# The output projection ahead of the next block's query projection on TensorE, in the second of two attentions

**Profile.** One profiled execution on the slowest core, in us unless ns is written; L12 is line 12 of the kernel. 1 busy time (PEld: TensorE's weight loads), 2 busy tenths in 40 slices (PEclk: granted clock), 3 DMA queues, 4 the chain that ended last, 5 costly groups with the idle time before them and its releaser, 6 DMA issues. The chain is left out here.

```text
span 810.1 us, 33669 instructions
## 1 busy us (share of the span) xinstructions
PE 702.5 (87%) x13537; PEld 525.0 (65%) x13537; DVE 643.9 (79%) x1669; ACT 521.3 (64%) x1037; POOL 539.2 (67%) x534
## 2 busy tenths in 40 slices
PE   7868999999998888988999999976899889989980
PEld 3556676676676666666667666754466566779870
DVE  6868898898998878989999998886699789437650
ACT  4655787787787776777778787862465347526540
POOL 5837787887887887787888888842100047737773
PEclk9989999999999999999999999995999999989995
DMA  8951000000000100000000013000000013356520
GB/s 226 311 131 33 2 0 0 0 0 0 0 0 3 30 20 18 17 15 17 26 16 15 15 28 106 2 2 2 0 1 1 1 55 128 119 158 175 160 86 15
DMA packets 46982, 39.17 MB, mean 48 GB/s; under 512 B 12507, under 2 KB 42661, under 8 KB 46909
## 3 DMA queue, kind: packets, MB, share of 16 engines
q1 hardware_dynamic: 42812, 28.69, 13.2%
q0 software_dynamic: 4096, 9.50, 3.4%
HBM read 20.22 MB, written 18.46 MB: 48 GB/s over the span
## 5 line engine op out<-in xcount | busy, mean ns | idle before, releaser
L900 POOL TENSOR_TENSOR logit<-logit,top 128x1024 f32<-128x1024 f32 x128 | 243.7, 1904 | 38.1 <-DVE top L744 37.9
L623 ACT ACTIVATE probT<-probT_ps 128x512 f32<-128x512 f32 x256 | 139.3, 595 | 90.2 <-PE probT_ps L465 89.3
L744 DVE TENSOR_REDUCE top<-logit 128x16 f32<-128x1024 f32 x128 | 156.0, 1219 | 3.3
L465 PE MATMUL probT_ps<-cst,logit 128*128 128x128 f32 x1024 | 141.5, 282 | 10.6 <-ACT logit L618 9.5
L465 PEld LDWEIGHTS probT_ps<-cst,logit 128*128 128x128 f32 x1024 | 112.8, 143 | 44.4 <-issue 35.6
L618 ACT ACTIVATE logit<-logit 128x1024 f32<-128x1024 f32 x128 | 135.8, 1061 | 0.9 <-POOL logit L900 0.9
L478 PEld LDWEIGHTS out_ps<-v_bd,probT 128*32 128x32 f32 x8192 | 83.8, 111 | 62.8 <-issue 46.0
L478 PE MATMUL out_ps<-v_bd,probT 128*32 128x18 f32 x8192 | 97.3, 187 | 19.8 <-ACT probT L623 8.2
L1148 POOL DMA_INDIRECT slots<-record,place_i x48 | 46.7, 974 | 89.2 <-DVE record L1467 77.0
L870 POOL TENSOR_SCALAR k_bd<-k_sb,cst 128x512 f32<-128x512 f32 x128 | 86.3, 693 | 2.6 <-issue 1.1
L452 PE MATMUL score_ps<-k_bd,q_sb 32*64 32x256 f32 x2048 | 76.5, 392 | 11.4 <-issue 7.3
(11 more groups left out here) (218 smaller groups left out, 1204.9 us busy)
## 6 DMA issues: line engine op xcount, KB each, us to landing
slots<-empty SPq DMA_DIRECT2D x1, 7224.0 KB, 33.3
dense_y<-slots SPq DMA_DIRECT2D x56, 129.0 KB, 2.5
ctx_in<-in_ctx SPq DMA_DIRECT2D x16, 256.0 KB, 2.8
w<-in_L_ffn_W SPq DMA_DIRECT2D x16, 128.0 KB, 2.6
out<-x_all SPq DMA_DIRECT2D x4, 256.0 KB, 2.9
out<-dense_y POOLq DMA_INDIRECT x56, 2.7
cst<-in_cst SPq DMA_DIRECT2D x1, 852.0 KB, 6.8
slots<-record,place_i POOLq DMA_INDIRECT x48, 2.6
```

The lines of the kernel that those rows point to most:

```text
L465: mm = pe.transpose(probT_ps[:, m, :], logit[2 * w + t][:, 2 * m:2 * m + 2, :], ident)
L623: act.activation(probT[t][:, 4 * half:4 * half + 4, :], probT_ps[:, 4 * half:4 * half + 4, :], ACT.Copy).then_inc(s_pTe, 1)
L744: dve.tensor_reduce(top[2 * w + t][:, :], logit[2 * w + t][:, :, :], AX.X, ALU.max).then_inc(s_top, 1)
L900: pool.tensor_tensor(logit[2 * w + t][:, :, :], logit[2 * w + t][:, :, :], top[2 * w + t][:, :].unsqueeze(2).to_broadcast([P, HEADS, SEQ]) ...
```

**Timings so far.**

| what | before |
|---|---|
| time, median of 3 runs | 809.47 us (808.07 to 811.16) |
| time of the profiled execution / its span | 812.02 us / 810.1 us |
| TensorE matmul busy, whole span | 702.5 us (87%) |
| VectorE busy, whole span | 643.9 us (79%) |
| ScalarE busy, whole span | 521.3 us (64%) |
| GpSimd busy, whole span | 539.2 us (67%) |
| cross attention, 383 to 502 us: TensorE / VectorE busy in each 17 us, mean | 15.47 / 15.70 us |
| the same: ScalarE / GpSimd | 13.40 / 14.26 us |
| granted TensorE clock in that stretch | 1.00 |

**Computes.**

```python
x = x + attention_self(layernorm(x))            # 16 heads of 8, causal, distance decay
x = x + attention_cross(ctx, layernorm(x))      # keys and values from ctx_1024, queries from x
x = x + experts(layernorm(x))                   # 8 experts, capacity T // 8, gelu

# attention_cross(kv, q): called with kv = ctx_1024, q = layernorm(x)
query  = (concat(q, sym) @ Wq + bq).reshape(B, S, H, D)
key_   = (concat(kv, sym) @ Wk + bk).reshape(B, S, H, D)
value  = (concat(kv, sym) @ Wv + bv).reshape(B, S, H, D)
logits = (einsum('bqhd,bkhd->bhqk', query, key_) + bias) / sqrt(D)
weights = softmax(where(mask, logits, finfo.min))
attn = einsum('bhqk,bkhd->bqhd', weights, value).reshape(B, S, F)
return attn @ Wo + bo
```

**Modification.** Where the step is even and the next block belongs to the cross attention (`near` is 1), the instructions of `project_out` are placed ahead of those of `project_q` in TensorE's program. In all other steps the order is as before.

```diff
-                    if near is not None:
-                        if h == 0:
-                            project_q(b + 1, near)
-                        else:
-                            project_v(b + 1, near)
-                    if not (first and u < 2):
-                        project_out(n - 2, (n - 2) // SELF if isinstance(n, int) else att)
+                    def add_up():
+                        if not (first and u < 2):
+                            project_out(n - 2, (n - 2) // SELF if isinstance(n, int) else att)
+
+                    if h == 0 and near:
+                        add_up()
+                        project_q(b + 1, near)
+                    else:
+                        if near is not None:
+                            if h == 0:
+                                project_q(b + 1, near)
+                            else:
+                                project_v(b + 1, near)
+                        add_up()
                     if started:
                         transpose_probs(n - 1, 1 - h, 1)
                         values(n - 1, 1 - h, 0, back, bpar)
```

**Estimate beforehand.** The prediction took the pace of the second attention to be set by a ring of work through VectorE. Gains of 0 to 0.05 us a block summed to 0 to 0.8 us over 16 blocks; forecast 809.0 us, range 805.0 to 811.5.

**After the run.** About level: a run takes 0.47% less time than it did.

The changed kernel takes 806.92 us (median of 10 runs, 804.21 to 809.05) against 811.13 us before on the same chips (median of 10, 808.07 to 812.42). The ratio is 0.9953, 95% interval 0.9936 to 0.9969: faster by 0.47%, some 3.8 us (the medians lie 4.2 us apart).

What follows compares the result with a forecast made beforehand.

Steps and rivals of the forecast that it cites:

- the likeliest case: Whole kernel: time within 0.5% of before, chance 0.77; slower by over 0.5% had 0.07.
- TensorE's idle time is filled: Start of each even step: most of the output projection's 0.61 us fits into TensorE's 0.85 us wait for the transposed context.
- The values are held by VectorE's residual addition: Even step: values start 0.15 us after the residual's end, 0.23 us after the transposes; earlier transposes only lengthen that wait.
- The sum: Even steps of the 16 blocks: net gain 0 to 0.05 us a block, 0 to 0.8 us over all.
- the ring that sets the pace: Second attention: the cycle of work that bounds the time, claimed to run through VectorE, the engine with least slack.
- the term: Forecast gain from the changed order: 0 to 0.05 us a block, 0 to 0.8 us over 16 blocks.
- The strongest way to a faster kernel: Even steps: transposes' end holds the values, 0.4 us a block, 6.4 us in all, 803 us; over 0.5% faster: chance 0.16.
- the rival: Values held by the transposes' end, not the residual: 6.4 us over 16 blocks; over 0.5% faster: chance 0.16.
- A later query projection that costs 2.4 us through ScalarE: Even steps: query projection delayed 0.15 us, reaching the ring through ScalarE; up to 812 us; over 0.5% slower: chance 0.07.

**Why the prediction was right in its time and wrong in its reason.**

The change acts once in each of 16 blocks, numbers 15 to 30; 15 to 17 and 30 are straight code, 18 to 29 a loop. The main cause of the measured 0.47%: in the straight blocks TensorE's own path set the pace, and the output projection moved into the 0.94 us in which TensorE had waited for the transposed context to be copied out of PSUM (its evacuation, by ScalarE). The order shortened TensorE's path by 0.45 us in such a block, and a pause of TensorE in the middle of the values got shorter too (0.91 to 0.46 us in block 16). With the changed order in these blocks alone the kernel took 808.5 us against 811.19 us (ratio 0.9967, 0.9948 to 0.9986). With two more matmuls behind the query projection, which make TensorE's path as long as before while VectorE's residual addition still comes early, it took 810.9 us (ratio 1.0012, 0.9991 to 1.0034), and the values of block 16 started 3.10 us after the evacuation of the context, as in the old order (3.11 us), and not 2.66 us.

The prediction was 809.0 us, in a range of 805.0 to 811.5 us, with no change beyond 0.5% as the likeliest case; the kernel took 806.92 us against 811.13 us. That it fell on the likeliest case is in part luck: the forecast gain was at most 0.8 us and the measured one some 3.8 us, and the ratio of 0.9953, with an interval down to 0.9936, lies just inside 0.5%.

- *TensorE's idle time is filled, the query projection starts 0.1 to 0.2 us later and the transposes some 0.4 us earlier.* The transposes came 0.39 us earlier in the block that was read, relative to the context's evacuation. The query projection came 0.06 us later (0.73 us after the evacuation began and not 0.67), less than forecast.
- *The values are held by VectorE's residual addition, which reads the same PSUM bank, so earlier transposes only lengthen that wait.* Right for the block that was read, one of the loop's steady rounds: the values started 3.35 us after the context's evacuation before and after, and the new 0.57 us of idle time named the residual as what ended it. Every second block of the loop gained 0.12 us, since there the values had followed the transposes directly. When VectorE's statistics of the finished blocks were left out (one run of either order), the same change was worth 0.34 us a block instead of 0.07 us, which shows what had hidden it.
- *The sum: 0 to 0.05 us a block, over all 16 blocks 0 to 0.8 us.* This step failed. It took one block from the middle of the loop for all sixteen, and with it the premise that the ring that sets the pace runs through VectorE. The nine blocks 21 to 29 gave 0.64 us together, close to the term. Blocks 15 to 17 gave 2.88 us, blocks 18 to 20 another 0.89 us, and block 30 with the end of the stretch 0.70 us, 5.1 us in all. Of these, 0.53 us in block 18 and 0.38 us behind block 30 are not shown to come from the order: with the changed order in the loop only, block 18 took 19.07 us (18.47 before), and the end of the stretch, from block 30's evacuation on, was as fast with the old order (38.75 us) as with the new one (38.72 us). Up to the even step of block 17 VectorE has no statistics of finished blocks to take (the first start at 312.4 us), and TensorE pauses in its straight code; so VectorE has slack there: in block 16 it waited 1.52 us for the values of the even step, where in the loop it waited 0.26 us.
- *The strongest way to a faster kernel: values held by the transposes, 0.4 us a block, 803 us in all.* This is what happened, in the straight blocks and in block 20 (16.34 to 15.99 us): the mechanism named as the rival was the true one there. The rival was treated as all or nothing, where it holds for some blocks and not for others.
- *A later query projection that costs 2.4 us through ScalarE.* Nothing of it showed: no block was slower in the changed kernel by more than 0.01 us.

What was not foreseen at all is the pause. In the three profiled executions with the old order in blocks 15 to 17 it summed to 3.03, 3.58 and 4.12 us over the three blocks, in the three with the changed order to 1.47, 1.75 and 2.02 us. The sets do not overlap, so about half of the gain in these blocks goes with the pause. The other half is the order itself: with the pauses taken off, the three blocks took 48.4 to 48.7 us in the old order and 47.1 to 47.4 us in the new one. The traces tie the pause to a packet of the DMA queue of kind "instruction". In block 16 the pause ends 1.26 to 1.49 us after such a packet has landed, and the packet starts 4.03 to 4.07 us after the context's evacuation in the three traces with the old order and 3.14 to 3.17 us in the three with the new one. So in the new order the packet comes 0.9 us earlier and the values only 0.45 us earlier, and the other 0.45 us is what the pause lost. No kernel isolated it.

Program order counts here because TensorE did its matmuls strictly as written: before the change the output projection, whose input had been ready for 0.54 us, ran only behind the query projection. The Trainium skill says so too ("PSUM — Partial Sum Buffer", Engine vs sequencer instructions): matmuls start and complete in program order. By that rule, the trace agrees.

**What to carry to other kernels.**

When two pieces of work stand behind a wait and only one of them needs what is waited for, put the other one first; it is worth the filled time only in the blocks where that engine sets the pace, and is handed back as a wait elsewhere. So price a change of a software pipeline for each kind of block, the straight ones at the start and end, the first rounds of the loop and its steady rounds, and not for one steady block times their number. A wait that vanishes (0.77 us of the residual) is no gain in itself: see whether the same engine waits again before the block ends.

**What the runs showed of the hardware.**

TensorE paused in the values of each of the blocks 15 to 18, the straight code and the first block of the loop, with no cause that its rows name (0.39 to 1.49 us; in the kernel with the two more matmuls only block 16 had one there). Further pauses stood in front of the scores in blocks 18, 19 and 30. The pause in block 16 always fell behind the 50th of 64 matmuls of the values, in the old order (0.91 and 1.46 us) and in the new one (0.46 and 0.73 us). Two more matmul calls earlier in the block, which the timeline counts as four, moved it to behind the 42nd: it belongs to a place in the program. Once the loop ran steadily, only 0.16 to 0.19 us were left, once in two blocks.

The profile's queue 8, of kind "instruction", moved 47 packets and 0.77 MB over the span, 16 KB a packet. Set beside the pauses they fit a late supply of instructions. From the first evacuated context to the last residual the seven kernels have 52 pauses of 0.22 us or more on TensorE whose end no other engine explains, leaving out the 0.90 us in front of block 15's query projection. Every one ended 1.22 to 1.50 us after a packet of this queue had landed. In block 16 of the kernel before, the packet ran from 284.27 to 285.25 us and the pause ended at 286.56 us; with the changed order in the loop only, from 285.84 to 287.40 us, and the pause ended at 288.72 us. The longer packet (1.56 us and not 0.98 us) makes the longer pause (1.46 us and not 0.91 us). In blocks 15 to 17 of the six kernels without added matmuls the packet starts 2.31 to 2.41 us behind the start of the second of the two projections, in both orders, so it seems to be asked for at a place of the program, and the new order reaches that place 0.94 us earlier. In the steady loop the queue moved one packet at most in some 160 us, and no pause was longer than 0.19 us. That the pause is a wait for instructions is argued from these times; no run isolated it.

The Trainium skill ("Runtime: NRT & Kernel Launch", Instruction fetch mechanics) says that an engine's sequencer streams the program through a queue of its own in blocks, and that the cost of crossing from one to the next is mostly hidden. In the steady loop the trace agrees; in the straight blocks it does not, if the pauses are of this kind: up to 1.49 us a block were not hidden.
